# A decoder block on eight cores: the last chunk reordered, the down product joined, a shorter first chain

### Which function is being tuned?

```python
qkvu = layernorm(x) @ W_qkvu.T
q, k, v, u = jnp.split(qkvu, 4, axis=-1)
q, k = silu(to_heads(q)), silu(to_heads(k))
for qi, ki, vi in blocks_of_64_tokens:
    qkv_none_diag = einsum('bhmd,bhde->bhme', qi * q_decay, kv)
    qk = einsum('bhmd,bhsd->bhms', qi, ki) * diag_decay
    qkv_diag = einsum('bhms,bhse->bhme', qk, vi)
    kv = block_decay * kv + einsum('bhsd,bhse->bhde', ki * k_decay, vi)
o = o * rsqrt(mean(o * o, axis=-1) + 1e-6)
x = x + (u * o) @ W_out.T
xf = layernorm(x)
g = einsum('th,ih->ti', xf, gate_w) * gate_s
u = einsum('th,ih->ti', xf, up_w) * up_s
x = x + einsum('ti,hi->th', silu(g) * u, down_w) * down_s
```

### Which lines change?

At the start, two warming matmuls are left out, the high part of the second prefix tile of x goes from VectorE to ScalarE, and VectorE makes the high part of the last k piece between two steps of the scale. VectorE makes the low part of the last prefix v tile ahead of the low part of w_q. In the chunks, ScalarE copies o before u. In the last chunk TensorE does both halves of the chunk's product and the third gated transposes between the two passes of u, and the output projection of tile 1 ahead of them. The squares of the third gate and up pieces move behind the high parts of x2 and the first silu. In the down product, the first block of the third piece is done for all tiles ahead of the last flag's branch, which now only adds low terms; the two blocks left follow for all tiles.

```diff
--- before.py
+++ after.py
@@ -113,7 +113,7 @@
 GT_AT, WO_AT, RES_AT, X2_AT = 1, 3, 3, 6
 GT_SPLIT_AT = 0
 
-FFN_NORMS = {0: "gu2", 12: "down"}
+FFN_NORMS = {2: "gu2", 12: "down"}
 
 FFN_SQUARES = {0: ("down0",), 4: ("down2",), 8: ("down1",)}
 FFN_HIGHS = {5: ("gate2",), 7: ("up2",), 13: ("down0",), 15: ("down1",), 17: ("down2",)}
@@ -139,7 +139,7 @@
 H_RING, HIGH_LAG, LOW_LAG = 4, 2, 3
 
 
-WARM_FIRST, WARM_NEXT, WARM_LAST = 22, 2, 3
+WARM_FIRST, WARM_LAST = 22, 3
 
 
 def build_program(nc, x_own, x_pre, w_in, w_down_s, small_in, out):
@@ -617,14 +617,13 @@
                 te.wait_ge(freed["fl"], i + 1)
                 some = te.value_load(lossy[0:1, i:i + 1], min_val=0, max_val=1)
                 before = turn[0], dict(last_of), dict(uses)
-                first, second = (exact, general) if i < len(LOOKS) - 1 else (general, exact)
-                with te.If(some == 0 if first is exact else some != 0):
-                    first()
+                with te.If(some == 0):
+                    exact()
                 turn[0] = before[0]
                 last_of.clear(), last_of.update(before[1])
                 uses.update(before[2])
                 with te.Else():
-                    second()
+                    general()
 
             def keep_warm(n):
 
@@ -636,7 +635,6 @@
             te.wait_ge(cst_ready, 1)
             normed_transposes("xp", xa, 0, xn_ready, 1)
             normed_transposes("xp", xa, 1, xn_ready, 2)
-            keep_warm(WARM_NEXT)
             norms("k")
             keep_warm(WARM_LAST)
             two_tiles_of_k()
@@ -704,20 +702,22 @@
                     g_transposes(0)
                 if c == 3:
                     weights_ready(te, "o")
-                    wo(0)
-                    token_major("u", xto, NT - 1, "u")
-                    g_transposes(1)
+                    wo(0, lambda: g_transposes(1))
+                    wo(1)
 
                     te.wait_ge(freed["sc"], 2 * NT)
                     last_use = [last_of[(turn[0] + n) % NMAIN] for n in range(NMAIN)]
                     last_of.clear(), last_of.update(enumerate(last_use, HPG))
                     ring[:] = score + [ring[(turn[0] + n) % NMAIN] for n in range(NMAIN)]
                     turn[0] = 0
-                    from_chunk(c, ps, (0,))
-                    wo(1)
-                from_chunk(c, ps, (1,) if c == NT - 1 else (0, 1))
-                if c == NT - 1:
-                    g_transposes(2)
+
+                    def last_chunk_and_gates():
+                        from_chunk(NT - 1, ps)
+                        g_transposes(2)
+
+                    token_major("u", xto, NT - 1, "u", between=last_chunk_and_gates)
+                else:
+                    from_chunk(c, ps)
                 if c + 2 < NT:
                     new_state(c + 1)
             look(0)
@@ -742,24 +742,37 @@
                     if k == X2_AT:
                         x2_transposes(1)
 
-            def down(i, terms):
+            def down(i, terms, done=0, until=FC):
 
                 weights_ready(te, f"down{i}")
                 _, _, b0, blocks = PIECES[PIECE_NO[f"down{i}"]]
-                for n_out, (t, a, b) in enumerate(OUT_TILES):
+                order = list(enumerate(OUT_TILES))
+                if i == 1:
+                    order = order[NT - 1:] + order[:NT - 1]
+                for n_out, (t, a, b) in order:
                     te.wait_ge(h_lo, STEPS_DONE[i][t // 2])
                     if i == 0:
                         claim("dn")
                     ps = bank_of["dn", n_out]
-                    for c in range(b0, b0 + blocks):
+                    for c in range(b0 + done, min(b0 + blocks, until)):
                         for n, (s, w) in enumerate(terms):
                             last = nc.tensor.matmul(ps[:, a:b], h_t[s][:, c, tile(t)], weight("down", w, c)[:, a:b],
                                                     start=(c == 0 and n == 0), stop=(c == FC - 1 and n == len(terms) - 1),
                                                     skip_group_check=True)
                     if c == FC - 1:
                         last.then_inc(pe["dn"], 1)
-                    if t == 2 and i < 2:
+                    if (i, n_out) in ((0, 2), (1, len(OUT_TILES) - 1)):
                         look(4 + i)
+
+            def last_low_terms():
+
+                weights_ready(te, "down2")
+                _, _, b0, blocks = PIECES[PIECE_NO["down2"]]
+                for n_out, (t, a, b) in enumerate(OUT_TILES):
+                    te.wait_ge(h_lo, STEPS_DONE[2][t // 2])
+                    for c in range(b0, b0 + blocks):
+                        nc.tensor.matmul(bank_of["dn", n_out][:, a:b], h_t[0][:, c, tile(t)], weight("down", 1, c)[:, a:b],
+                                         start=False, stop=False, skip_group_check=True)
 
             def run(i, exact):
 
@@ -774,15 +787,21 @@
 
             def second_exact():
                 run(1, True)
-                for i in range(2, len(LOOKS)):
+                for i in range(2, len(LOOKS) - 1):
                     chosen(i)
 
             def second_general():
-                for i in range(1, len(LOOKS)):
+                for i in range(1, len(LOOKS) - 1):
                     run(i, False)
 
             chosen(0)
             either_way(1, second_exact, second_general)
+            down(2, SECOND_EXACT, 0, 9)
+            te.wait_ge(freed["fl"], len(LOOKS))
+            some = te.value_load(lossy[0:1, len(LOOKS) - 1:len(LOOKS)], min_val=0, max_val=1)
+            with te.If(some != 0):
+                last_low_terms()
+            down(2, SECOND_EXACT, 1)
 
 
         @block.scalar
@@ -870,12 +889,14 @@
                 act.wait_ge(pe["u"], c + 1)
                 copy(u_sb[:, c, :], bank_of["u", c][:]).then_inc(freed["u"], 1)
 
-            def o_out(c):
+            def o_out(c, between=None):
                 act.wait_ge(pe["o"], c + 1)
                 if c >= 2:
 
                     act.wait_ge(pe["gt"], c - 1)
                 copy(o_sb[:, c % 2, :], bank_of["o", c][:]).then_inc(freed["o"], 1)
+                if between:
+                    between()
 
                 act.wait_ge(freed["o"], c + 1)
                 if c >= 1:
@@ -900,6 +921,7 @@
             decay_heads(range(H - 4))
             square("k", ["k0", "k1", "k2"])
             x_high("xp", xtp, 0, x_hi, X_UP, bank_of["xp", 0])
+            x_high("xp", xtp, 1, x_hi, X_UP, bank_of["xp", 1])
             for piece in ("k0", "k1"):
                 high(piece)
             act.wait_ge(arg_ready, 1)
@@ -975,28 +997,25 @@
             for c in range(NT):
                 if c + 2 < NT:
                     p_high(c + 1, 0)
-                    u_out(c + 1)
                     p_high(c + 1, 1)
-                if c >= 2:
+                    o_out(c, lambda: u_out(c + 1))
+                if c == 0:
+                    square("gu1", ["up1"])
+                if c == 2:
 
                     act.wait_ge(pe["st"], NT - 1)
-                    x_high("gt", gt, c - 2, g_hi, 1.0, bank_of["gt", c - 2])
+                    x_high("gt", gt, 0, g_hi, 1.0, bank_of["gt", 0])
+                    o_out(c)
+                    high("gate1")
+                    x_high("gt", gt, 1, g_hi, 1.0, bank_of["gt", 1])
+                    p_high(c + 1, 0)
+                    p_high(c + 1, 1)
                 if c == NT - 1:
                     high("up1")
                     look("up0")
-
+                    x_high("gt", gt, 2, g_hi, 1.0, bank_of["gt", 2])
+                    o_out(c)
                     u_out(c)
-                    x_high("gt", gt, 2, g_hi, 1.0, bank_of["gt", 2])
-                if c >= 2:
-                    o_out(c)
-                if c == 2:
-                    high("gate1")
-                    p_high(c + 1, 0)
-                    p_high(c + 1, 1)
-                if c < 2:
-                    o_out(c)
-                if c == 0:
-                    square("gu1", ["up1"])
 
             act.wait_ge(pe["o"], NT)
             act.wait_ge(inter_done, NT)
@@ -1004,11 +1023,9 @@
 
             act.wait_ge(pe["sc"], NT)
             act.wait_ge(pe["vo"], NT)
-            square("gu2", ["gate2"])
             x_high("x2", x2t, 0, x2_hi, X_UP, bank_of["x2", 0])
             x_high("x2", x2t, 1, x2_hi, X_UP, bank_of["x2", 1])
-
-            square("gu2", ["up2"])
+            square("gu2", ["gate2"])
 
             def hidden_high(k):
                 half, c = STEPS[k]
@@ -1022,6 +1039,7 @@
                 nc.scalar.activation(silu_g[:, k % H_RING, :], bank_of["gu", k][:, 0:HALF], ACT.Silu,
                                      scale=sc_gate[:, c:c + 1]).then_inc(silu_done, 1)
                 if k == GT_SPLIT_AT:
+                    square("gu2", ["up2"])
                     x_high("gt", gt, 3, g_hi, 1.0, bank_of["gt", 3])
                 if k in ACT_LOOKS_AT:
                     look(ACT_LOOKS_AT[k])
@@ -1096,7 +1114,7 @@
 
```

(32 more changed lines are left out.)

### What did one profiled run look like?

The page is one execution under the profiler, slowest core; times in us unless marked ns, Lnnn a source line. Parts: engine busy times, 40 slices in busy tenths (PEclk is TensorE's granted clock), DMA queues, the critical chain, the costliest instruction groups (busy, mean ns, idle before and its releaser), DMA issues.

```text
span 180.2 us, 3800 instructions; the slowest of 8 cores (178.6 to 180.2 us)
## 1 busy us (share of the span) xinstructions
PE 169.7 (94%) x1474; PEld 114.5 (64%) x1474; DVE 135.5 (75%) x270; ACT 127.8 (71%) x213; POOL 56.1 (31%) x65
## 2 busy tenths in 40 slices
PE   7779999999999999999999999999999999999970
PEld 7764645765444454568784566948889888664640
DVE  2379787958995768986999678979799689990160
ACT  3789999797899676597879687676994699521000
POOL 2127133999002533681422531022113000000080
PEclk9999999999999999999999999999999999999998
DMA  3999916005164203470111190226000000000033
GB/s 104 264 316 302 345 78 233 4 0 158 75 233 142 95 0 100 147 281 10 57 62 58 60 344 9 64 116 229 7 0 4 0 0 4 4 4 0 4 120 122
DMA packets 5127, 18.70 MB, mean 104 GB/s; under 512 B 624, under 2 KB 880, under 8 KB 3952
## 3 DMA queue, kind: packets, MB, share of 16 engines
q1 hardware_dynamic: 4960, 18.35, 29.9%
q10 hardware_dynamic: 144, 0.02, 0.1%
HBM read 17.32 MB, written 1.05 MB: 102 GB/s over the span
## 4 chain that ended last, share of the span: by engine, by line
PE 69%; ACT 10%; DVE 6%; POOL 5%; issue 4%; DMA 3%; DVEq 0%; ACTq 0%; POOLq 0%
PE main L441 14%; PE main L597 12%; PE main L501 10%; PE sc_ps L597 10%; PE main L756 8%; PE sc_ps L441 3%; DMA xa<-x_pre 3%; PE sc_ps L756 3%; PE main L419 2%; POOL kd_region L1417 2%; ACT kvq_up L790 2%; DVE kvq_up L1128 2%; ACT att_h L790 2%; PE main L569 2%; POOL tmp L1433 1%
## 5 line engine op out<-in xcount | busy, mean ns | idle before, releaser
L501 PE MATMUL main<-xto_region,kvq_up 128*128 128x512 f16 x84 | 18.4, 379 | 0.0
L597 PE MATMUL main<-pre_v,gate_region 128*128 128x256 f16 x96 | 14.4, 272 | 0.6 <-DVE h L1382 0.4
L756 PE MATMUL main<-stacks,att_h 128*128 128x512 f16 x66 | 14.7, 379 | 0.0
L1552 POOL TENSOR_TENSOR xa<-xa,u_sb 128x512 f32<-128x512 f32 x3 | 3.8, 1268 | 34.5 <-DVE u_sb L1409 34.4
L597 PE MATMUL main<-pre_v,kvq_up 128*128 128x256 f16 x96 | 14.4, 273 | 0.0
L1128 DVE SCALAR_TENSOR_TENSOR kvq_up<-raw,w_scale,kvq_up 128x2048 f16<-128x2048 f32 (+2 forms) x7 | 11.9, 1727 | 3.1 <-ACT kvq_up L790 3.1
L501 PEld LDWEIGHTS main<-xto_region,kvq_up 128*128 128x128 f16 x84 | 8.2, 100 | 9.4
L597 PE MATMUL sc_ps<-pre_v,kvq_up 128*128 128x256 f16 x80 | 12.0, 273 | 0.0
L597 PE MATMUL sc_ps<-pre_v,gate_region 128*128 128x256 f16 x80 | 12.0, 272 | 0.0
L1433 POOL TENSOR_TENSOR tmp<-kd_region,tmp 128x512 f16<-128x512 f32 x7 | 9.4, 1356 | 7.2 <-ACT tmp L790 5.2
L441 PE MATMUL main<-wu_region,xto_region 128*128 128x512 f16 x48 | 11.0, 380 | 0.1
(11 more groups left out here) (226 smaller groups left out, 434.1 us busy)
## 6 DMA issues: line engine op xcount, KB each, us to landing
raw<-w_gate SPq DMA_DIRECT2D x2, 1024.0 KB, 5.7
raw<-w_up SPq DMA_DIRECT2D x2, 1024.0 KB, 5.4
xa<-x_pre SPq DMA_DIRECT2D x2, 512.0 KB, 7.1
raw<-w_v SPq DMA_DIRECT2D x2, 512.0 KB, 10.1
xb<-x_own SPq DMA_DIRECT2D x1, 1024.0 KB, 13.7
raw<-w_q SPq DMA_DIRECT2D x1, 1024.0 KB, 16.4
raw<-w_u SPq DMA_DIRECT2D x1, 1024.0 KB, 7.4
raw<-w_o SPq DMA_DIRECT2D x1, 1024.0 KB, 5.4
```

The lines of the kernel that those rows point to most:

```text
L501: last = nc.tensor.matmul(ps[:], weight(m, s, c)[:, g * P:(g + 1) * P], a[w][:, c, :], start=(c == 0 and n == 0), stop=(c == DC - 1 and n ...
L597: last = nc.tensor.matmul(ps[:, i * HALF:(i + 1) * HALF], weight(m, w, c)[:, cc * P:(cc + 1) * P], x2t[part][:, cc, tok], start=(part == 0 ...
L756: last = nc.tensor.matmul(ps[:, a:b], h_t[s][:, c, tile(t)], weight("down", w, c)[:, a:b], start=(c == 0 and n == 0), stop=(c == FC - 1 an ...
```

### What were the times without the change?

| | |
|---|---|
| time, median of 3 runs | 186.03 us (183.12 to 186.17) |
| profiled execution, its own time | 182.03 us |
| span of its slowest core | 180.2 us |
| TensorE busy | 169.7 us (94%) |
| VectorE busy | 135.5 us (75%) |
| ScalarE busy | 127.8 us (71%) |
| GpSimd busy | 56.1 us (31%) |
| chain that ended last, TensorE's share | 69% |

### What happened to the run time?

Slower: a run takes 1.3% more time than it did.

The changed kernel took 187.52 us in the median of ten runs, against 185.84 us for the kernel before. The ratio is 1.013, with a 95% interval of 1.0074 to 1.0185. It is slower by 1.3%, where the prediction said 185.0 us, 1.0 us faster than the 186.03 us known then, and its range ended at 186.5 us.

A forecast was written before the change was run, and what follows sets the result against it. The prediction took TensorE to bound the kernel where the change acts, so only its gaps could be won. Its terms summed as -0.2 - 0.1 - 0.7 - 0.2 + 0.7 = -0.5 us; it forecast 185.0 us, range 182.0 to 186.5.

The forecast's parts named there:

- The chunks: In the four attention chunks: 0.7 us of TensorE's 0.85 us gaps won, 0.2 us more from normed transposes read before gate2's square.
- the 0.1 us expected from the earlier low part of v: At the start: VectorE's early low part of v removes a TensorE wait, taken as 0.1 us.
- The end: After the down product: tiles come four matmuls apart, not six, so the end moves about 0.7 us later.
- The additions' term: At the end: the third GpSimd addition ends about 1.2 us later, after VectorE's, moving the end by about 0.7 us.
- The start: Two warming matmuls go; a shorter queue ahead of the first weight's norm sums gives some 0.2 us.
- The strongest other way: Freed gaps reappear as gate and up waits for ScalarE's later squares, whole 1.2 us tail stays: 187.2 us; no separate chance.
- The sum: All terms together: -0.2 - 0.1 - 0.7 - 0.2 + 0.7 = -0.5 us, with 185.0 us predicted.

### Why was the prediction wrong?

The main cause of the slower time is the join. The change lets all versions of the first two down pieces run into one shared piece of code. So the jump that leaves the exact version, over the whole unused general version, no longer stands behind the last matmul but ahead of 30 of them. It takes 3.3 to 3.9 us in every kernel. In the kernel before it ran beside the last 17 matmuls, already queued, and cost nothing. In the changed kernel the queued matmuls covered the jump, but 0.8 us behind it TensorE's sequencer stopped once more, for 2.2 to 2.8 us, and TensorE stood still for 1.0 to 1.9 us on every core, 1.54 us in the mean, with no semaphore missing. With the join undone alone and the new tile order kept the gap was gone and the kernel took 185.96 us (ratio to the kernel before 1.0023) instead of 187.52 (1.013); with the whole down product of before it took 184.65 us (0.9989); with the join kept and no block of work ahead of the branch the gap was 2.8 to 3.3 us and the time 188.32 us (1.0142).

Point by point:

- **The chunks: right.** The prediction gave 0.7 us for the gaps of TensorE between chunks and 0.2 us for the high parts of x2 ahead of a square. The gaps fell from 0.85 to 0.05 us, and the stretch from the first own k matmul to the down product went from 111.9 to 110.7 us on the undisturbed cores, 1.2 us, in which the 0.1 us expected from the earlier low part of v is included. With the warming matmuls and the down product of before put back the kernel took 183.87 us, 0.8% less than the kernel before.
- **The end: the step that failed.** The prediction charged the end with +0.7 us, for the last additions that come closer together, and nothing else; the jump to the join, the branch and the code behind them had no term. The additions' term was mis-sized too, but the other way: from TensorE's last matmul to the end of the span took 6.12 us against 5.70, +0.42 us. The missing term, 1.54 us in the mean, is larger than all the gains together. A change of control flow changes the stream of instructions, and no row of the matmuls holds the price of that. The trace of the kernel before did hold it: on core 0 the jump over the general version starts at 171.6 us and takes 3.58 us.
- **The start: wrong, with the wrong sign.** "Some 0.2 us" were to come from a shorter queue ahead of the norm sums. Those wait for ScalarE's last square; on core 4 they ended 0.64 us after it, where it was 0.54 us before, and TensorE idled 0.47 us in place of the warming. Instead, the granted clock fell to 0.50 between 10 and 18 us on four of eight cores. Over all profiled kernels this happened on 23 of 56 cores without the two warming matmuls, and on 1 of 24 with them. The worst core began its own k matmuls at 45.99 us, where the latest of the kernel before began at 43.38 us. As the metric is the slowest of eight cores, one fallen clock is enough. In time the two matmuls are worth less than that suggests, and their worth is not settled: putting them back took 184.65 us to 183.87 us when the old down product was there, and 187.52 us to 188.02 us with the join; leaving them out of the kernel before gave a ratio of 1.0037 (0.9987 to 1.0086). The Trainium skill, "TensorE: Matmul & The Clock Gate", section "What's actually happening", has TensorE at 1.2 or 2.4 GHz by how busy it has just been; the granted clocks 0.50 and 1.00 of the profiles agree with it.
- **The strongest other way** was named as ScalarE's later squares holding up the gate and up work, at 187.2 us. The number is near, the mechanism isn't: that stretch became shorter on every core that the first down matmul did not hold up.
- **The sum.** Its terms add up to -0.5 us, which from 186.03 us gives 185.5 us; the forecast of 185.0 us lies half a microsecond below it without a reason. That step did not decide the outcome, as 187.52 us lies above both.
- **The balance.** From the first down matmul to the end of the span the cores took 27.2 us in the mean and 25.0 us before: +2.2 us, of which 1.54 us gap, 0.42 us the last additions, and 0.2 us not assigned. Ahead of it the gain of the chunks and the fallen clocks nearly cancel: the first down matmul began at 154.65 us in the mean and 154.75 us before, but at 157.32 against 155.29 us on the latest core. The measured medians differ by 1.68 us.

### What carries over to other kernels?

When a change moves code behind a join of branches or adds a branch, give it a price of its own, and look in the trace of the kernel before for how long its jumps take. Here a jump over one unused piece took 0.3 to 0.4 us on most cores and the jump over the whole unused version 3.5 us. The queued matmuls hid that, but TensorE could go on only 3.0 to 4.1 us after the jump's end, and of this only the matmuls issued in between are free. A join close to the end has nothing behind it that could make up for the gap, so prefer a duplicated tail to a shared one there. And work that only keeps TensorE busy cannot be judged by the queue it shortens; count the cores whose granted clock falls, over several executions, for the slowest core sets the time.

### What did the runs show of the hardware that was not expected?

- A long jump took 3.3 to 3.9 us on all 80 profiled cores, and with 17 matmuls queued ahead of it it left no gap of its own. The gap came 0 to 11 matmuls later.
- A gap of TensorE can stand in plain straight-line matmuls, with every semaphore in time. Two warming matmuls added 160 us earlier moved it from behind the tenth matmul to behind the seventh, and split off the branch's own 0.70 us.
- Reading a flag and branching on it keeps TensorE's sequencer for 1.0 us (171.08 to 172.07 us on core 4 with the warming matmuls back). It cost TensorE 0.69 to 0.70 us on all eight cores where three matmuls had been issued since the last stop, and nothing visible where nine had.
- A gap of 2 to 3 us late in the kernel can be paid twice: after it 12 matmuls took 4.44 us instead of 2.75 us on a core whose granted clock fell.
- The first down matmul waited 0.59 to 1.16 us on 17 of the 56 profiled cores without the two early warming matmuls and on none of 24 with them, although it stands 110 us later. The profile puts most of these waits down to VectorE, but the records of the sequencer show a jump again: the one just ahead took 1.7 to 2.3 us on exactly these 17 cores, up to 1.2 us on the other 39, and 0.3 us on the 24. Why it is longer there no run shows.
